# Last layer's lead reordered: two tiles convolved lane by lane, three gate projections moved into the scan

**Profile.** One profiled execution on the slowest core, in us unless ns is written; L12 is line 12 of the kernel. 1 busy time (PEld: TensorE's weight loads), 2 busy tenths in 40 slices (PEclk: granted clock), 3 DMA queues, 4 the chain that ended last, 5 costly groups with the idle time before them and its releaser, 6 DMA issues.

```text
span 261.5 us, 5274 instructions; the slowest of 8 cores (257.8 to 261.5 us)
## 1 busy us (share of the span) xinstructions
PE 213.4 (82%) x1800; PEld 164.0 (63%) x1800; DVE 183.9 (70%) x316; ACT 134.2 (51%) x224; POOL 116.2 (44%) x122
## 2 busy tenths in 40 slices
PE   0399959886968898779979899848987898978984
PEld 0288746754646456658958753437866777867863
DVE  1369685478894026468786556459999999999962
ACT  2153622554215775355443347699749749756210
POOL 4480021240110001123120361299999999999940
PEclk9999968799997999999997999997999999999998
DMA  5999999200000000000000000497000000000002
GB/s 103 223 299 339 341 243 273 74 0 4 0 3 0 3 3 0 0 3 0 1 1 3 0 0 0 50 301 300 3 3 1 3 0 4 3 0 3 0 3 80
DMA packets 9145, 17.42 MB, mean 67 GB/s; under 512 B 1744, under 2 KB 3792, under 8 KB 9120
## 3 DMA queue, kind: packets, MB, share of 16 engines
q1 hardware_dynamic: 8448, 17.01, 22.5%
q10 hardware_dynamic: 672, 0.09, 0.2%
HBM read 16.54 MB, written 0.56 MB: 65 GB/s over the span
## 4 chain that ended last, share of the span: by engine, by line
PE 49%; DVE 18%; issue 12%; POOL 7%; ACT 6%; DMA 3%; DVEq 2%; SPq 0%; ACTq 0%; POOLq 0%
PE psum L369 9%; PE psum L495 6%; DVE store_linear L1615 6%; PE psum L1387 4%; PE psum L376 4%; POOL store_emb_w L1312 3%; PE psum L363 3%; PE psum L1371 3%; DMA x_rows<-given_x 3%; DVE store_scores L932 3%; PE psum L484 3%; PE psum L1420 3%; PE psum L1323 3%; ACT store_emb_w L695 2%; PE psum L457 2%
## 5 line engine op out<-in xcount | busy, mean ns | idle before, releaser
L1312 POOL TENSOR_TENSOR store_emb_w<-store_linear,store_scores 128x1024 f32<-128x1024 f32 x30 | 70.8, 2389 | 2.5 <-DVE store_linear L1615 2.3
L1615 DVE TENSOR_TENSOR_SCAN store_linear<-store_w,psum 128x512 f32<-128x512 f32 x40 | 45.9, 1199 | 3.7 <-ACT store_w L1564 3.7
L764 POOL TENSOR_TENSOR rstd<-mean_var,eps 128x2 f32<-128x2 f32 x14 | 2.8, 198 | 80.2 <-DVE mean_var L725 80.2
L1564 ACT ACTIVATE store_w<-store_emb_w,decay_rate 128x510 f32<-128x510 f32 x44 | 30.3, 714 | 8.1 <-DVE store_linear L1615 8.1
L1387 PE MATMUL psum<-ident,store_emb_w 128*128 128x128 f32 x240 | 32.3, 280 | 1.3 <-POOL store_emb_w L1312 1.3
L1387 PEld LDWEIGHTS psum<-ident,store_emb_w 128*128 128x128 f32 x240 | 26.9, 144 | 4.1 <-issue 1.9
L363 PE MATMUL psum<-ident,rows 128*128 128x128 f32 x56 | 11.6, 344 | 17.8 <-DVE rows L731 17.7
L1371 PE MATMUL psum<-store_w,store_emb_w 32*128 32x128 f32 (+1 forms) x384 | 19.6, 291 | 6.9 <-DVE store_linear L1615 5.9
L495 PE MATMUL psum<-store_scores 32*128 32x256 f32 x256 | 19.1, 412 | 5.7 <-DVE store_scores L932 2.3
L1371 PEld LDWEIGHTS psum<-store_w,store_emb_w 32*128 32x128 f32 (+1 forms) x384 | 16.7, 193 | 11.2 <-issue 10.9
L1615 DVE TENSOR_TENSOR_SCAN store_linear<-decay,psum 128x512 f32<-128x512 f32 x20 | 23.3, 1196 | 0.0
(11 more groups left out here) (182 smaller groups left out, 408.4 us busy)
## 6 DMA issues: line engine op xcount, KB each, us to landing
store_scores<-c_rows SPq DMA_DIRECT2D x8, 512.0 KB, 11.0
store_emb_w<-given_emb_w SPq DMA_DIRECT2D x3, 1024.0 KB, 15.3
store_emb_w<-given_emb_w SPq DMA_DIRECT2D x1, 1536.0 KB, 18.8
store_w<-given_w SPq DMA_DIRECT2D x2, 512.0 KB, 10.4
in_w<-given_in_proj SPq DMA_DIRECT2D x1, 1024.0 KB, 14.4
store_w<-given_w SPq DMA_DIRECT2D x1, 1024.0 KB, 10.0
row_vectors<-given_rows SPq DMA_DIRECT2D x2, 384.0 KB, 12.5
x_rows<-given_x SPq DMA_DIRECT2D x2, 256.0 KB, 5.4
```

The source lines that it names most:

```text
L1312: pool.tensor_tensor(seen[q % NS][:], state[q % NH][:], c_pair(q), ALU.mult)\
L1564: act.activation(by_element(decay[s % ND][:])[:, :, 1:T], by_element(dt[m % 2][:])[:, :, 1:T], ACT.Exp, scale=keep.decay_rate[:, m * N + S ...
L1615: dve.tensor_tensor_scan(state[s // 2 % NH][:, n % 2, :], decay[s % ND][:], inflow_view(s), 0.0, ALU.mult, ALU.add).then_inc(state_ready, 1)
```

**Old kernel.**

| what | value |
|---|---|
| median of 3 timed runs | 278.0 us (277.13 to 280.3) |
| the profiled execution's own time | 263.04 us |
| its span on the slowest core (core 1) | 261.5 us; the eight cores 257.8 to 261.5 |
| granted TensorE clock by core | 0.957 to 0.967 |
| busy, of the span | PE 82%, DVE 70%, ACT 51%, POOL 44% |
| scans on DVE, L1615 | 60 whole ones: 45.9 + 23.3 us, 1.2 us each |
| products on POOL, L1312 | 30 of 128x1024: 70.8 us, 2.39 us each |

**Task.**

```python
xz = einsum('bsd,ed->bse', xn, in_proj_w)           # 2 x 512 features
x_in, z = split(xz, 2)
u = silu(causal_conv_4_taps(x_in) + conv_b)
dt_r, B, C = split(einsum('bsd,ed->bse', u, x_proj_w), [64, 80])
dt = softplus(dt_r @ dt_proj_w + dt_proj_b)
# h = h * exp(dt * A) + (dt * u) * B ;  y = sum over the 16 states of h * C
y = y + u * D_param
y = y * silu(z)
return x + gate * (y @ out_proj_w.T)
```

**Change tried.** It makes these edits:

- Tiles 0 and 1 of x are projected, begun and convolved by lane (256 columns) in PSUM banks of their own, tiles 2 and 3 whole; the taps follow a fixed order, counted by one semaphore.
- Of z only tile 0 is projected and passed through Silu in the lead. Tile 1 is projected behind dt and B, tile 2 behind the first inflow, tile 3 behind the second. ScalarE copies these three out of PSUM (Copy, no Silu); one Silu over the three, 128x1536, follows decay 11 of the second scanned tile, and a small Exp behind it.
- The copy of dt*u for the first tile is moved behind two decays, and the one for the third tile is moved from behind decay 14 to decay 12.
- VectorE makes two of the seven spread copies of B, GpSimd the other five.
- For the second tile the steps of dt are two to four states later.

```diff
+DVE_SPREADS, POOL_SPREADS = (1, 2), (0, 3, 4, 5, 6)
...
-    x_bank = [bank(2), bank(3), bank(4), bank(5)]
-    z_bank = [bank(0), bank(1), bank(2), bank(3)]
     dbl_bank = y_bank[:].rearrange("p k d -> p (k d)")
+    z_bank = [bank(2), dbl_bank, front, front]
...
+    X_PIECES = [(m, b) for b in LANES for m in (0, 1)] + [(2, None), (3, None)]
+    CONV_ORDER = [(piece, late) for b in LANES for late in range(1, TAPS) for piece in X_PIECES[2 * b:2 * b + 2]] \
+        + [(X_PIECES[4 + i], late) for i, late in ((0, 1), (0, 2), (1, 1), (0, 3), (1, 2), (1, 3))]
+    CONV_DONE = {m: max(i for i, (piece, _) in enumerate(CONV_ORDER) if piece[0] == m) + 1 for m in range(MT)}
+
+    def x_piece(m, b):
+
+        return bank(m - 2) if b is None else bank(2 + 2 * b + m)[:, 0:T]
...
         pool.wait_ge(b_ready, 1)
-        for i in range(len(SPREADS)):
-            if i == 1:
+        for i in POOL_SPREADS:
+            if i == POOL_SPREADS[1]:
                 pool.wait_ge(dtu_ready, 1)
-            spread_b(pool, i)
+            spread_b(pool, i, pool_spread)
...
         for m in (2, 3):
-            project_in(x_bank[m], m, x_done)
-        for m in (0, 1):
-            project_in(z_bank[m], MT + m, z_done)
-        for m in range(MT):
+            project_in(x_piece(m, None), m, x_done)
+        project_dbl(0)
+        project_in(z_bank[0], MT, z_done)
+        for m in (1, 2, 3):
             project_dbl(m)
         pe.wait_ge(bc_copied, 1)
         project_dt(0)
         turn_b()
-        for m in (2, 3):
-            project_in(z_bank[m], MT + m, z_done)
+        project_in(z_bank[1], MT + 1, z_done)
         turn_dtu(0)
-        pe.wait_ge(z_ready, MT)
+        pe.wait_ge(z_ready, 1)
         make_inflow(0)
+        project_in(z_bank[2], MT + 2, z_done)
...
                 if m + 1 < MT:
-                    if n == 1:
+                    if m == 0 and n == 0:
+                        pe.wait_ge(z_kept, 2)
+                        project_in(z_bank[3], MT + 3, z_done)
+                    if n == (3 if m == 0 else 1):
+                        if m == 0:
+                            pe.wait_ge(z_kept, 3)
                         project_dt(m + 1)
-                    if n == 9:
+                    if n == (11 if m == 0 else 9):
                         turn_dtu(m + 1)
...
+        def keep_z(m):
+            act.wait_ge(z_done, m + 1)
+            act.activation(z_act[:, m, :], z_bank[m], ACT.Copy).then_inc(z_kept, 1)
+
+        def gate_kept_z():
+            act.wait_ge(z_kept, 3)
+            act.activation(z_act[:, 1:4, :], z_act[:, 1:4, :], ACT.Silu).then_inc(z_ready, 1)
+            act.activation(m_warm[:], keep.eps[:], ACT.Exp)
+
-        for m in (0, 1):
-            make_u(m)
-        for m in (0, 1):
-            make_z(m)
-        for m in (2, 3):
-            make_u(m)
+        for i in range(5):
+            first_tap(i)
+        make_u(0)
+        first_tap(5)
+        make_u(1)
+        make_u(2)
+        make_z(0)
+        make_u(3)
         act.activation(m_warm[:], keep.eps[:], ACT.Exp)
         soften(0, 0)
         act.wait_ge(b_turned, 1)
         act.activation(b_t[:], b_bank, ACT.Copy).then_inc(b_ready, 1)
         for part in (1, 2):
             soften(0, part)
-        for m in (2, 3):
-            make_z(m)
-        copy_dtu(0)
+        keep_z(1)
...
                 if m + 1 < MT:
-                    if n in (5, 6, 8):
-                        soften(m + 1, (5, 6, 8).index(n))
-                    if n == 14:
+                    steps = (7, 8, 9) if m == 0 else (5, 6, 8)
+                    if n in steps:
+                        soften(m + 1, steps.index(n))
+                    if m == 1 and n == 11:
+                        gate_kept_z()
+                    if n == (12 if m == 1 else 14):
                         copy_dtu(m + 1)
                     if n == 15:
                         make_skip(m + 1)
-                if m == 0 and n == 2:
+                if m == 0 and n == 1:
+                    copy_dtu(0)
+                if m == 0 and n == 3:
+                    keep_z(2)
                     make_skip(0)
+                if m == 0 and n == 5:
+                    keep_z(3)
...
         make_relu(0)
         make_dt(0)
         make_dtu(dve, 0)
+        for i in DVE_SPREADS:
+            spread_b(dve, i, dve_spread)
         for m in range(MT):
             for n in range(N):
...
-                if m + 1 < MT and n == 6:
+                if m + 1 < MT and n == (9 if m == 0 else 6):
                     make_dt(m + 1)
-                if m + 1 < MT and n == 7:
+                if m + 1 < MT and n == (10 if m == 0 else 7):
                     make_dtu(dve, m + 1)
```

More of the change, by code:

```diff
@@ L1201, in mamba @@
     gated, feats_ready = sem("gated"), sem("m_feats_ready")
-    x_done, z_done, conv_begun, conv_step, conv_ready = (
-        sem(n) for n in ("x_done", "z_done", "conv_begun", "conv_step", "conv_ready"))
+    x_done, z_done, conv_begun, conv_step, z_kept = (
+        sem(n) for n in ("x_done", "z_done", "conv_begun", "conv_step", "z_kept"))
     u_ready, z_ready = sem("u_ready"), sem("z_ready")
     dbl_done, bc_copied = sem("dbl_done"), sem("bc_copied")
-    b_turned, b_ready, spread_ready = sem("b_turned"), sem("b_ready"), sem("spread_ready")
+    b_turned, b_ready, pool_spread, dve_spread = sem("b_turned"), sem("b_ready"), sem("pool_spread"), sem("dve_spread")
     c_out, c_in = sem("c_out"), [sem(f"c_in{j}") for j in range(N // 2)]
@@ L1217, in mamba, with u_piece, taps_of @@
     out_done, out_ready = sem("m_out_done"), sem("m_out_ready")
+    X_PIECES = [(m, b) for b in LANES for m in (0, 1)] + [(2, None), (3, None)]
[4 more added lines that the diff above has]
+        return bank(m - 2) if b is None else bank(2 + 2 * b + m)[:, 0:T]
+    def u_piece(m, b):
+        return u_act[:, m, :] if b is None else u_act[:, m, b * T:(b + 1) * T]
+    def taps_of(view, b):
+        return by_element(view) if b is None else view.unsqueeze(1)
     def dt_bank(m):
@@ L1238, in group_at, with spread_b @@
         return [g for g in range(len(GROUPS)) if first_state(g) == s]
-    def spread_b(eng, i):
+    def spread_b(eng, i, done):
         first, count = SPREADS[i]
@@ L1250, in spread_b @@
                           mask[:].unsqueeze(1).unsqueeze(3).broadcast_to(shape), ALU.mult)\
-           .then_inc(spread_ready, 1)
+           .then_inc(done, 1)
     def make_dtu(eng, m):
@@ L1328, in project_lane @@
             for k in range(FT):
-                last = pe.matmul(x_bank[m][:, b * T:(b + 1) * T], keep.in_w[:, k, m * P:(m + 1) * P],
+                last = pe.matmul(x_piece(m, b), keep.in_w[:, k, m * P:(m + 1) * P],
                                  feats[:, k, b * T:(b + 1) * T], start=(k == 0), stop=(k == FT - 1))
-            if b == B - 1:
-                last.then_inc(x_done, 1)
+            last.then_inc(x_done, 1)
         def project_dbl(m):
@@ L1360, in make_inflow @@
             i = SPREADS.index((first, count))
-            pe.wait_ge(spread_ready, i + 1)
+            if i in DVE_SPREADS:
+                pe.wait_ge(dve_spread, DVE_SPREADS.index(i) + 1)
+            else:
+                pe.wait_ge(pool_spread, POOL_SPREADS.index(i) + 1)
             pe.wait_ge(dtu_t_ready, m + 1)
@@ L1379, in add_y @@
                 pe.wait_ge(y_copied, m)
+            if q == 0:
+                pe.wait_ge(z_kept, 1)
             if j == 0:
@@ L1527, in scalar_program, with first_tap @@
             last.then_inc(feats_ready, 1)
-        for m in range(MT):
-            act.wait_ge(x_done, m + 1)
-            act.activation(u_act[:, m, :], x_bank[m], ACT.Identity, bias=col["conv_b"][:, m:m + 1],
+        def first_tap(i):
+            m, b = X_PIECES[i]
+            act.wait_ge(x_done, i + 1)
+            act.activation(u_piece(m, b), x_piece(m, b), ACT.Identity, bias=col["conv_b"][:, m:m + 1],
                            scale=col["conv"][:, m * TAPS + TAPS - 1:m * TAPS + TAPS]).then_inc(conv_begun, 1)
         def make_u(m):
-            act.wait_ge(conv_ready, m + 1)
+            act.wait_ge(conv_step, CONV_DONE[m])
             act.activation(u_act[:, m, :], u_act[:, m, :], ACT.Silu).then_inc(u_ready, 1)
@@ L1580, in vector_program @@
     def vector_program(dve):
[L1581 to L1596, removed]
+        done = {}
+        for i, (piece, late) in enumerate(CONV_ORDER):
+            m, b = piece
+            if late == 1:
+                dve.wait_ge(conv_begun, X_PIECES.index(piece) + 1)
+            else:
+                dve.wait_ge(conv_step, done[piece])
+            tap = TAPS - 1 - late
+            view = taps_of(u_piece(m, b), b)[:, :, late:T]
+            dve.scalar_tensor_tensor(view, taps_of(x_piece(m, b), b)[:, :, 0:T - late],
+                                     col["conv"][:, m * TAPS + tap:m * TAPS + tap + 1], view,
+                                     ALU.mult, ALU.add).then_inc(conv_step, 1)
+            done[piece] = i + 1
         def make_relu(m):
```

(2 more changed lines are left out.)

**After the run.** The kernel now needs 5.2% more time.

| | kernel before | changed kernel |
|---|---|---|
| median, the recorded comparison (23 runs each) | 278.0 us (263.8 to 286.0) | 279.84 us (276.84 to 283.81) |
| recorded ratio | | 1.052, 95% interval 1.046 to 1.059: slower |
| same two kernels, later, beside the fifth experiment | 265.45 us | 270.57 us, ratio 1.018 (1.008 to 1.028) |
| same two kernels, later again, beside the control | 265.88 us | 271.01 us, ratio 1.0095 (1.003 to 1.016) |
| median span of undisturbed cores | 259.7 us (100 spans, beside the first four experiments) | 263.0 us (71 spans, recorded runs) |

A forecast was written before the change was run, and what follows sets the result against it. The last layer's serial lead and VectorE's gapless scans behind it set the end: first scan 1.5 us earlier, 0.3 us given back, net 1.2 to 1.5 us gained, giving 276.6 us, range 274.6 to 278.4.

The forecast's parts named there:

- The lead: Before the last layer's first scan: taps start about 2.0 us earlier, table loads and Silus leave; first scan 1.5 us earlier.
- Gain of the first scan is gain of the end, unless a new wait opens: Last layer's scans: VectorE busy 19.00 of 19.00 us, so what the first scan gains, the end gains.
- The z chain in tile 0: First scanned tile: z2, z3 and copies stand before dt of tile 1 and the third inflow; 0.3 us given back.
- The late Silu: Second scanned tile: Silu of about 1.6 us and two 1.28 loads block ScalarE 4.3 us, less than six decays' 6.8.
- The other side: Tile 0 chain 2 us late for scan 6, scans starved 1 us at late Silu: 279.6 us; slower by over 1%, 0.06.

The follow-up runs named there:

- the fifth experiment: Changed kernel without z2, z3 and their copies, dt and dt*u of tile 1 at their old places, nine dummy matmuls added: 263.1 us, 0.988 of the kernel before.
- the control: The kernel before, unaltered, timed in the place of a variant against itself: 265.56 us, ratio 1.004 (0.999 to 1.009).
- the first four experiments: Changed kernel, each with one edit: z2 and z3 left out 272.02 us; dt*u one scan later 268.31; z3 behind third inflow 272.54; nine dummy matmuls 272.62.

**Why the prediction was wrong.**

The prediction said 276.6 us, 1.4 less than before, range 274.6 to 278.4. The changed kernel took 279.84 us, and was recorded as 1.052 times the kernel before. (Half clock is a granted TensorE clock of 0.50, 1.2 GHz; undisturbed cores have a mean granted clock of 0.94 or more; scans are counted from 0.) The main cause within the changed code: the work moved into the first scanned tile costs more there than the lead gains. On most undisturbed cores the lead, up to the first scan, got 1.3 us shorter (24.95 to 23.65) and the first tile 4.1 us longer (19.1 to 23.2), the second 0.7 us longer, and the median span of such cores 3.0 us (260.4 to 263.4, both kernels in one comparison). With the lead kept and the first tile put back (two z projections and their copies left out, dt and dt*u of the second tile at their old places, nine dummy matmuls added between the projection of z1 and the first inflow) the first tile took 19.0 us and the kernel 0.988 times the time of the one before.

- **The lead.** It said that convolution by lane starts about 2.0 us earlier and takes 9.1 instead of 8.15 us, that two table loads and two Silus leave the path, and that the inflow takes over as the last wait, so that the first scan comes 1.5 us earlier. The taps began 3.0 us after the first operation on the features instead of 5.0, and took 9.56 us in all: the twelve half taps ran 0.39 us apart behind one gap of 0.38 us, 5.16 us together, and the six whole ones took 4.40 instead of 4.1. The first scan waited last for the inflow and came 1.3 us earlier. This step held, in mechanism and nearly in size.
- **Gain of the first scan is gain of the end, unless a new wait opens.** Right: with the first tile put back as said above, no scan of it waited, and undisturbed cores took 258.55 us against 260.4 in the kernel before. The forecast's fault lies in the new waits.
- **The z chain in tile 0.** This is the step that failed: it held that the third inflow, behind the projections of the gate's tiles 2 and 3 (z2 and z3) and ScalarE's copies of them, would be ready about when scan 6 wants it, and priced all of it at 0.3 us. On the one core without half clock scan 6 waited 1.25 us; on most, with half clock, two scans waited 2.73 us (scan 4 0.76 and scan 6 1.97). The chain goes from TensorE to ScalarE and back twice before that inflow, and each stream is in order: ScalarE stood 3.77 us before the copy of z2 with the decay of scan 4 behind it, and TensorE could not make the third inflow, whose bank was free at 172.84, until 176.47. Leaving z2 and z3 out shortened the tile by 2.8 us. Putting z3 behind that inflow made it 0.9 us longer, as the scans then waited for decays that stood behind the copy of z3 in ScalarE's stream.
- **The clock.** Not in the prediction at all. z2 falls into 3.4 us at a granted clock of 0.50 behind a stretch, from 4.6 to 1.5 us before the first scan, in which TensorE was busy 0.72 of 3.10 us. The kernel before, which projected two z tiles just ahead, was busy 2.26 of 3.10 us there and met its half clock five microseconds into the scan, where no scan waited for TensorE. Nine dummy matmuls put into that stretch, and nothing else, removed the interval on all eight cores and 1.6 us of the tile. The Trainium skill, "TensorE: Matmul & The Clock Gate", section "What's actually happening", states that activity releases the throttle and that its default is the halved clock. The traces agree in part: the clock stayed at 1.00 with the dummy matmuls (busy 2.83 of 3.10 us, from 5.3 to 2.2 us before the first scan) and fell behind 0.72 of 3.10 us, but one core of the changed kernel was busy only 0.77 of 3.10 us there and kept 1.00. That the gap brings the half clock on is shown by filling it; why that core was spared stays open.
- **dt*u of tile 1.** Not in it either: it was moved from behind scan 7 to behind scan 10 and I priced the move at nothing. Behind scan 7 it starts while GpSimd waits for the pair's second state; behind scan 10 it starts in the middle of a product and ends 0.55 us after it (184.10 plus 1.88 against 180.75 plus 4.68). That makes it 1.2 us longer (1.88 against 0.67). One scan later it took 0.76 us and the first tile 1.1 us less, but on seven of eight cores the second tile took 1.1 us more, as a scan there waited some 1.1 us more for a late GpSimd product; mended alone, this term was worth nothing on them. The eighth, at full clock there, had no such wait. The Trainium skill, "SBUF — State Buffer", section "SBUF: two separate sides", says that a VectorE operation with two SBUF inputs and a GpSimd operation that reads SBUF exclude each other for the whole instruction. The traces agree: dt, whose one input is in PSUM, took 0.67 us although it ran within the GpSimd product before (182.39 to 183.06, the product until 183.12).
- **The sum of tile 0.** 1.25 (chain at full clock) + 1.6 (half clock: 23.2 against 21.6 us with the dummy matmuls) + 1.2 (dt*u) = 4.05 of the 4.1 us measured.
- **The late Silu.** It said that the Silu over three z tiles in the second scanned tile, with its table loads, blocks ScalarE 4.3 us and fits into the six decays it is ahead. Right: 4.3 us (202.19 to 206.48), no scan waited, and the second tile took 20.2 us where the clock was full.
- **The other side.** It named this chain, 2 us late for scan 6, together with 1 us of scans starved of decays at the late Silu, as the way to 279.6 us, at small odds (0.06 for slower by over 1%). The first half was the right mechanism: the chain's wait stands on every core, only longer under half clock. The second half did not come. That 279.6 lies so near to 279.84 is luck, as the measured time is that of cores at a granted clock of 0.81, and neither half clock nor dt*u was in that sum.
- **The rest of 1.052.** With a high clock on all cores the changed kernel took 1.018 (1.008 to 1.028) and 1.0095 (1.003 to 1.016) times the kernel before in two later comparisons. The rest goes with a granted clock of 0.81 in pairs of cores; in the two traces that have it, it begins 16 to 20 us after the start on four cores and at 142 us on two, each time in code that the change does not touch. In the recorded runs 3 of 23 executions of the kernel before were free of it, by their times, and none of the changed kernel. Later, on another chip, it showed in 5 of 12 executions of the changed kernel and in 2 of 35 of the one before, and on a third in 13 of 23 executions of variants of the changed kernel and in 2 of 13 of the one before. That the change brings it on is likely by these counts, but no run shows how.

**What to carry to other kernels.**

Work moved "behind" a critical stage is not free because the engines have room on average: follow each move through the in-order streams, and ask for each wait it adds what stands behind it in that stream. Look also at what the moved work was filling: here it kept TensorE busy just ahead of the place where the next work became critical, and nine dummy matmuls in that place won 1.6 us of the tile back. And where VectorE works on two SBUF operands beside a GpSimd that is nearly always busy, place it where GpSimd waits anyway: one scan more or less made it 0.76 or 1.88 us long. Follow such a gain to the next tile, too, before counting it: here the next one took it back.

**What the runs showed of the hardware.**

- A tensor-tensor operation on VectorE with both operands in SBUF took 0.67 us when it began ahead of a GpSimd product (which then took 2.61 instead of 2.37 us) and 1.88 us when it began within one.
- Stretches at a granted clock of 0.50 lasted 3.4 us in most places (6.8, 10.2 and 13.7 us in some), and where one falls decides its price: at most 0.1 us at 174.1 in the kernel before, five microseconds into the scan, 1.6 us at 167.8 in the changed one, 1.57 us in the lead of the two cores of the kernel before that had it there (26.52 against 24.95 us).
- The granted clock of 0.81 came to pairs of cores: in one execution, of the kernel without z2 and z3, cores 0, 1, 4 and 5 had mean clocks of 0.86 to 0.87 and cores 2, 3, 6 and 7 of 0.945 to 0.954. The Trainium skill, "TensorE: Matmul & The Clock Gate", section "Seeing it yourself", describes such a clock (13/16) as taking a whole die; here two of the four cores of each die had it, and the measurement decides.
